# Causal masks of a peak search: one 128x128 product per bank, or four column tiles of 32

## What was changed

Each mask is written by four products, one for each 32 queries, in four column tiles of TensorE. The product of queries q to q+31 covers the keys q to 127 of the square, so its columns are 128, 96, 64 and 32 (twice that where a bank has two squares). All eight products of a peak load their own 32 columns of `pick`.

```diff
                     bank = p_m[:, j % 2 * 2 + par].rearrange("p (x w) -> p x w", w=P)
                     x = {"whole": bank[:, 3:], "mixed": bank[:, 0:4:3], "halves": bank[:, 1:4:2]}[kind]
-                    pe.matmul(x, pick[:], above[:, 0:x.shape[1]], start=True, stop=False, skip_group_check=True)
+                    for q in range(0, P, 32):
+                        pe.matmul(x[q:q + 32, :, q:], pick[:, q:q + 32], above[:, 0:x.shape[1], q:], start=True,
+                                  stop=False, tile_position=(0, q), skip_group_check=True)
```

## The computation

```python
q = (x @ W_q).reshape(b, s, H, HD).transpose(0, 2, 1, 3)     # s = 2048, H = 16, HD = 16
k = (x @ W_k).reshape(b, s, H, HD).transpose(0, 2, 1, 3)
scores = jnp.einsum('bhqd,bhkd->bhqk', q, k)
causal = jnp.triu(jnp.ones((s, s), dtype=bool), k=1)
scores = jnp.where(causal, -jnp.inf, scores)
attn = jax.nn.softmax(scores / jnp.sqrt(jnp.float32(HD)), axis=-1)
```

## Baseline

| | |
|---|---|
| time, median of 3 (lowest to highest) | 719.83 us (719.72 to 726.57) |
| the profiled execution's own time | 723.2 us |
| its span on the slowest core (core 6) | 720.4 us |
| spans of the eight cores | 712.1 to 720.4 us |
| granted TensorE clock, share of full speed | 0.962 to 0.973 |
| TensorE matmul (PE) / weight load (PEld) busy | 647.3 us (90%) / 380.6 us (53%) |
| VectorE (DVE) / ScalarE (ACT) / GpSimd (POOL) busy | 542.9 us (75%) / 433.9 us (60%) / 170.2 us (24%) |
| L1039, the masks: matmuls / busy, mean | 160 / 28.6 us, 262 ns |
| L854 and L857, the maxima: count / busy | 256 / 306.7 us |

### Profiler output for the unedited kernel

One profiled execution on the slowest core, in us unless ns is written; L12 is line 12 of the kernel. 1 busy time (PEld: TensorE's weight loads), 2 busy tenths in 40 slices (PEclk: granted clock), 3 DMA queues, 4 the chain that ended last, 5 costly groups with the idle time before them and its releaser, 6 DMA issues. The chain is left out here.

```text
span 720.4 us, 13085 instructions; the slowest of 8 cores (712.1 to 720.4 us)
## 1 busy us (share of the span) xinstructions
PE 647.3 (90%) x4964; PEld 380.6 (53%) x4964; DVE 542.9 (75%) x735; ACT 433.9 (60%) x815; POOL 170.2 (24%) x328
## 2 busy tenths in 40 slices
PE   1789798899999999999999999879899799897987
PEld 1677343434434444344444444233588788686957
DVE  4795499988999989999998999291076787766632
ACT  2554148377788877888878888849536151633141
POOL 1450134211202222013121031270632322202020
PEclk9889799999999999999999999979899999998989
DMA  6959811192000840007400000660110000000000
GB/s 192 292 183 202 205 42 59 21 200 48 3 17 3 135 91 4 17 2 123 102 4 19 1 18 32 172 186 25 55 56 24 1 0 1 1 1 0 1 30 29
DMA packets 26214, 46.76 MB, mean 65 GB/s; under 512 B 7272, under 2 KB 13544, under 8 KB 24488
## 3 DMA queue, kind: packets, MB, share of 16 engines
q1 hardware_dynamic: 25288, 42.99, 24.6%
q10 hardware_dynamic: 864, 2.95, 1.3%
HBM read 29.54 MB, written 15.86 MB: 63 GB/s over the span
## 5 line engine op out<-in xcount | busy, mean ns | idle before, releaser
L989 ACT ACTIVATE prob<-p_score 128x512 f32<-128x512 f32 x510 | 277.1, 611 | 74.0 <-PE p_score L1013 65.5
L854 DVE TENSOR_REDUCE part_max<-p_peak 128x2 f32<-128x1024 f32 x224 | 267.5, 1216 | 27.3 <-PE p_peak L1047 25.0
L1047 PE MATMUL p_peak<-k_op,q_op 48*128 48x512 f32 (+3 forms) x640 | 195.6, 424 | 0.0
L1013 PE MATMUL p_score<-q_op,k_op 50*128 50x512 f32 (+3 forms) x601 | 189.4, 408 | 3.6 <-DVE part_max L854 1.5
L1075 PE MATMUL p_out<-prob,v_op 128*32 128x256 f32 (+3 forms) x2008 | 166.7, 410 | 0.9 <-ACT o_t L995 0.4
L1013 PEld LDWEIGHTS p_score<-q_op,k_op 50*128 50x128 f32 x601 | 87.6, 186 | 97.0 <-DVE part_max L854 49.9
L796 POOL TENSOR_SCALAR_AFFINE_SELECT prob<-prob 128x256 f32<-128x256 f32 (+1 forms) x112 | 52.0, 481 | 193.0 <-ACT prob L989 193.0
L1047 PEld LDWEIGHTS p_peak<-k_op,q_op 48*128 48x128 f32 x640 | 88.0, 187 | 14.2 <-issue 13.8
L1075 PEld LDWEIGHTS p_out<-prob,v_op 128*32 128x32 f32 x2008 | 41.3, 108 | 75.2 <-issue 39.3
L1758 PE MATMUL d_h<-x_t,up_half 128*128 128x512 f32 x288 | 74.4, 418 | 4.8 <-PEq L612 2.7
L1771 PE MATMUL d_y<-down_half,d_hidden 128*128 128x256 f32 x576 | 75.3, 292 | 3.6 <-DVE d_hidden L1497 3.6
(11 more groups left out here) (169 smaller groups left out, 677.1 us busy)
## 6 DMA issues: line engine op xcount, KB each, us to landing
q_op<-q_parts SPq DMA_DIRECT2D x18, 256.0 KB, 8.6
k_op<-k_parts SPq DMA_DIRECT2D x18, 256.0 KB, 8.6
q_parts<-a_parts SPq DMA_DIRECT2D x8, 512.0 KB, 6.4
k_parts<-a_parts SPq DMA_DIRECT2D x8, 512.0 KB, 10.0
ctx<-o_t SPq DMA_DIRECT2D x16, 256.0 KB, 2.0
x_early<-in_x SPq DMA_DIRECT2D x4, 512.0 KB, 7.8
num<-ctx SPq DMA_DIRECT2D x16, 128.0 KB
inv_rows<-inv SPq DMA_DIRECT2D x16, 128.0 KB
```

What stands on the lines that cost most here:

```text
L854: dve.tensor_reduce(part_max[:, g, 2 * p:2 * p + 2, at], tile, AX.X, ALU.max)\
L989: act.activation(prob[:, i % ST.PBUF, par, :], bank_of(u, z, s, par), ACT.Exp, scale=SCALE)\
L1013: return pe.matmul(out[:, at:at + n], k_op[z][half(par, ROWS), p, kb * P:(kb + 1) * P], q_op[z][half(par, ROWS), p, q0:q0 + n], start=True ...
L1047: return pe.matmul(bank[:, at:at + n], q_op[y][half(par, PROD), p, q0:q0 + P], k_op[y][half(par, PROD), p, key:key + n], start=start, stop ...
```

## A guess before measuring

TensorE was taken to bound the masked steps; 65 exposed steps gaining about 0.05 us each give 3 us, or 7 us at 0.1 us, taken as 4 us. Forecast 716 us, 709 to 724 us in 8 of 10 cases.

## Timing with the edit

The edit cost 1.7% of the run time.

The kernel with the change takes 735.22 us (median of 4; 732.08 to 758.16) against 720.25 us before (median of 4): a ratio of 1.0173, interval 1.0096 to 1.025. It is slower, by 1.7%. The profiled execution took 735.22 us; its slowest core is now core 7, with a span of 733.5 us, and the spans of the eight cores run from 712.7 to 733.5 us. In most kernels of this study, the one before too, some executions grant a few cores less clock than the others, which spreads the times; so lengths of stages are read on all eight cores, and ratios and times of the median core leave out the executions that this made slow.

The account below looks back on a forecast made before the run.

Parts of the forecast that it names:

- TensorE bounds the masked steps, so shorter masks shorten them: In masked steps VectorE waits for the peak products; exposed masks cost 18.3 us on the path, 2.5% of the time.
- The gain is one change of tiling, some 0.05 to 0.1 us a step, 4 us in all: 65 masked steps: one tiling change saved, about 0.05 us each, 3 us; 0.1 us, 7 us if loads hide; 4 taken.
- The first 44 peaks go at VectorE's pace; 15 of the 80 masked steps lie there, and only the other 65 count: Before any score VectorE sets the pace, so 15 masked steps are not exposed; 65 are, 26 with one square per bank.
- The way to a slower kernel: the sixteen small instructions don't overlap, about 735 us: Masked steps stream 320 or 640 columns a bank: about 0.13 us more in 26, 0.30 in 39; over 1% slower, 0.15.

## Review

### Why the prediction was wrong

The forecast was 716 us, a small gain; measured were 735.22 us, 1.7% more than before. The main cause is the clock of TensorE in the lead, the stretch in which the first 44 peaks are made before any score. With column tiles in place of the 128x128 masks the granted clock of the lead was 0.74 to 0.89 on the eight cores, where it had been 0.89 to 0.96, and the lead grew from 68.6 to 81.5 us on the median core. With the lead's masks alone put back to one product it was 68.9 us again on the median core, and the median core of an execution took 707.2 to 711.0 us, against 714.3 to 717.2 us for the kernel before.

- *TensorE bounds the masked steps, so shorter masks shorten them.* Held. A masked step behind the lead is 0.12 to 0.13 us shorter, and the stage from the first to the last product with the values went from 363.6 to 357.6 us.
- *The gain is one change of tiling, some 0.05 to 0.1 us a step, 4 us in all.* The mechanism held and the size was a little low. The time from the start of the products with the values, which are column tiles too, to the mask behind them went from 0.57 to 0.46 us. The Trainium skill, page "TensorEngine Tiling (Array Packing)", section "Key Properties", states that a change of the tiling mode drains TensorE; the trace agrees, with those 0.11 us. The mask itself gave little: from mask to score 0.20 and 0.31 us (0.21 and 0.33 before), where 0.17 and 0.28 had been put from its widest tile and an estimate of 0.03 us for the small loads of a bank. 65 steps of 0.125 us would be 8 us; the stage shows 6.0, and where the other 2 went was not followed.
- *The first 44 peaks go at VectorE's pace; 15 of the 80 masked steps lie there, and only the other 65 count.* This is the step that failed. It took a pace that nearly holds at 2.4 GHz for a property of the lead. At 1.2 GHz a step of the lead took 2.3 us while VectorE's reduction took 1.23 us, so TensorE set the pace. The kernel before shows this in its first masked steps: at 1.2 GHz two of their masks stand 2.85 us apart. The 15 masks counted as free cost 12.9 us on the median core, more than the 6.0 us that the other 65 gave.
- *The way to a slower kernel: the sixteen small instructions don't overlap, about 735 us.* The time is near by luck, as the reason is another. The tiles do overlap: eight tiles to two banks take no longer than the two products did (0.20 and 0.21 us). With the tiles in the later steps only, the median span was 711.1 us against 714.2 us before.

What made the clock stay low was narrowed, not settled. Column tiles that cover every key kept it low too (lead 83.1 us on the median core), and so did leaving the lead's masks out altogether, on six of eight cores. The kernel issues products of zeros ahead of the peaks of the lead; one more of these, 128x128, ahead of each mask brought the clock back to 0.89 to 0.97, at the price of a lead of still 79.6 us on the median core, as the added products took TensorE's time. So the 128x128 masks had been part of the work that brings the clock up and holds it, and the column tiles did not replace them in that. Which property of a column tile matters is open. The Trainium skill, page "TensorE: Matmul & The Clock Gate", Part 1, states that TensorE is throttled by default and that activity releases it; the added product of zeros agrees, from 0.74 to 0.89 at the lowest core. Yet after the change PE shows as busy for 8.00 us of every 8 from 76 to 116 us on core 6, all at 0.50, so busy time in the profile did not tell which level was granted.

The 128x128 masks alone don't secure the clock either: with the lead's masks put back it fell a second time on two cores of eight (leads of 71.3 and 76.6 us). Why it fell there was not followed.

The small products themselves explain little of the loss. In the lead a masked step with two squares per bank took 1.39 us at 2.4 GHz after the change and 1.29 us before, and 2.95 and 2.85 us at 1.2 GHz; by estimate that is under 2 us in 15 steps, of 12.9 us.

On the slowest core, 2.2 us of the 13.1 us lie behind the last product with the values, and another 2.2 us in a later start of the lead. Two cores of the profiled execution had 212 us behind that last product, the slowest at a clock of 0.89; with column tiles in all masks and the added products of zeros the eight cores had 204.7 to 207.2 us. These parts are not put down to the change.

### What to carry to other kernels

A stage that waits for another engine is safe from a slower TensorE only at the clock that it was profiled at: before work is taken from such a stage, look at the granted clock in windows of a few microseconds, above all behind an idle stretch, and ask what brings the clock back. A change that pays in one stage need not be made in all: with the lead's masks left as one product the kernel kept the gain behind the lead (356.9 us, before 363.6) and on the median core lost nothing in it (68.9 us, before 68.6). With eight cores the time is that of the worst one, so a clock that comes back late on one core or falls there once more is paid in full.

### What the runs showed that was not expected

- Column tiles that cover every key keep TensorE as long as the 128x128 products (from mask to peak 0.23 us for one square per bank, before 0.21, both at 2.4 GHz in the lead), and yet the clock came back at 116 to 124 us on core 6 in place of 84 to 92 us.
- Removing work made the lead longer: without its 15 masks it was 76.6 us on the median core, in one execution, against 68.6 us with 128x128 masks, at a clock of 0.62 to 0.91.
- In the lead, where a 128x128 product of zeros stands ahead of the masks of a step, the column tiles add a change of tiling in place of saving one: from the start of that product to the mask 0.32 us after the change (125.28 to 125.60 on core 2), before it 0.23 us (124.86 to 125.09 on core 6), both at 2.4 GHz.
